# Layer 0 attention: queries projected in turned form for two chunks at once

## The chip, the cores and the metric

The kernel is one program on one core of a Trainium2 chip. The metric is device time in microseconds (us) of one execution, from the kernel's start to its end; lower is better. TensorE does the matmuls, VectorE (DVE) and ScalarE (ACT) the work between them, GpSimd (POOL) and SyncE (SP) the rest and the transfers.

## The reference

Two transformer layers. Only the attention of layer 0 is touched by the change:

```python
B, N, C = x.shape                       # 4, 1024, 512; H = 16 heads of 32; BLOCK = 64
qkv = (x @ Wqkv + bqkv).reshape(B, N, 3, H, hd)
...
def body(S, xs):
    qb, kb, vb = xs
    scores = jnp.einsum('bhid,bhjd->bhij', qb, kb) * intra_decay[None]
    o_intra = jnp.einsum('bhij,bhjd->bhid', scores, vb)
    o_inter = jnp.einsum('bhid,bhde->bhie', qb * q_decay[None, :, :, None], S)
    S_new = blk_decay[None, :, None, None] * S + jnp.einsum('bhjd,bhje->bhde', kb * k_decay[None, :, :, None], vb)
    return (S_new, o_intra + o_inter)
...
return out @ Wout + bout
```

A layer norm without weights stands ahead of it. After it come layer 0's feed-forward with ternary weights, then layer 1's attention and its gated feed-forward.

## The kernel before

The stage `layer0_attention` takes the 4096 tokens in 32 chunks of 128 (`CHUNKS`), the four sequences one behind the other, and carries one state of 32 x 32 for each head from chunk to chunk. The order of the work is written by hand: each engine runs a function `tick(t, p)` for t = -2 to 33, and tick t does different steps of neighbouring chunks. Engines meet only by counting semaphores; `need(engine, semaphore, count)` is a wait. TensorE and VectorE run ticks 4 to 29 in a hardware loop of two ticks each (`ticks`, L39), the other engines have all ticks written out.

In tick t TensorE (L473 to L547) does, in this order: the query projection of chunk t (`project(t, p, PQ)`, into bank `ps_q`); the turning of queries and keys of chunk t-1 by four 128 x 128 transposes each (`turn`, L461, into `ps_qt` and `ps_kt`); the key projection (`ps_k`); the turning of the normalised input of chunk t+1 (`ps_x`); the 32 small matmuls of the state update of chunk t-1 (L505); the value projection (`ps_v`); the 32 score matmuls of chunk t-1 (L519, four heads' rows side by side, into the banks `ps_q`, `ps_k`, `ps_qt`, `ps_kt`); the output projection of chunk t-2 (`ps_x`); and the 32 + 32 matmuls of the output of chunk t-1 (L538 from the state, L544 from the masked scores, into `ps_o`).

A projection is `three_pass` (L62): the input and the weights are each split into a high and a low part, and for each of four slices of 128 channels there are the products high-high, low-high and high-low, so 12 matmuls of 512 columns with 12 loads of a 128 x 128 stationary operand. In the projections of queries, keys and values the stationary operand is the turned input, `xt_hi` or `xt_lo`, and the moving one is the weights, so tokens come out on the partitions. That is why queries and keys have to be turned before the scores.

Around it, for queries: VectorE adds the bias along the free axis and copies to `qkv` (`evacuate`, L374); TensorE turns; ScalarE copies `ps_qt` to `qt` (L328); VectorE multiplies `ps_qt` with `q_decay` into `q_dec` (L394). VectorE's order in a tick is: evacuate queries, `q_dec`, layer norm statistics of chunk t+2 (L399), evacuate keys, L407, `xt_lo` (L411), evacuate values, `xn` (L420), four masks (L428), `s_sb` (L434), the state (L441, L447), `ot_lo` (L450). ScalarE's is: `qt`, `kt` (L330), `xt_hi` (L335), `ot_hi` (L345), and in ticks 2 to 9 two sums of 128 x 1024 (L348). POOL does the reciprocal roots (L274, L276), `k_dec` (L282) and in ticks 14 to 29 a ternary piece (L250 to L254). Ahead of tick 1 the weights are loaded and split: queries in tick -1, keys and values in tick 0 (L306 on ScalarE, L366 on VectorE).

## Time and profile before

| | us |
|---|---|
| median of 3 runs | 2955.7 |
| lowest, highest | 2954.99, 2957.23 |
| the profiled execution | 2957.25 |
| its span, first to last instruction | 2955.5 |
| mean granted TensorE clock | 0.987 of 2.4 GHz |
| TensorE matmuls busy | 2834.6 (96% of the span) |
| weight loads, VectorE, ScalarE, POOL busy | 1986.1, 1821.2, 1290.5, 1412.8 |

The stage in question ends at about 556 us of the span, and TensorE's matmul rows cover 99.75 us of each 100 us between 100 and 500 us in it. A matmul row begins where the matmul is issued and ends at a modelled end, so rows of neighbouring matmuls overlap; the pitch, from one start to the next, is what a matmul costs in a stream. A weight load has a row of its own (PEld) and runs beside the matmul ahead of it. Rows of a timeline merge repeated instructions ("x32").

### The profile page before, as it was taken

Reading aid. Unit: us, or ns where it says so; the run is one execution under the profiler, and the core shown is the slowest. Engines: PE = TensorE matmul, PEld = TensorE weight load, DVE = VectorE, ACT = ScalarE, POOL = GpSimd, SP = SyncE. Lnnn points to the kernel's source line nnn. Section 1 sums busy time; section 2 is a strip of 40 time slices with the busy share of each in tenths; the row PEclk is TensorE's granted clock in tenths of the full one; section 3 lists DMA queues with packets and bytes.
Section 4 is the critical chain, followed back from the end, with each engine's and each line's share of the span. In section 5 each row is a group of like instructions: output and inputs, shape, how many; then the busy total and the mean of one; then the engine's idle time right before and its main releaser. Section 6 shows DMA issues by size and latency. Waiting matters only on the chain. (4 is left out here: it accounts for less than half of the span.)

```text
span 2955.5 us, 54017 instructions
## 1 busy us (share of the span) xinstructions
PE 2834.6 (96%) x20928; PEld 1986.1 (67%) x20928; DVE 1821.2 (62%) x2691; ACT 1290.5 (44%) x2023; POOL 1412.8 (48%) x1000
## 2 busy tenths in 40 slices
PE   7999999799999997899999999999999799999999
PEld 5777777588888886555555555555554278888887
DVE  5556666577777764766666666666666734444444
ACT  3221111366666663455555555555555522222222
POOL 1014565123332322577777777777777622222222
PEclk9999999999999998899999999999999999999999
DMA  3221211122222224122222222222222232222221
GB/s 129 89 61 51 71 57 57 35 70 86 100 91 85 85 92 175 46 72 73 76 77 79 80 74 72 72 73 77 77 72 85 91 127 92 86 89 89 85 89 46
DMA packets 125581, 238.94 MB, mean 81 GB/s; under 512 B 13424, under 2 KB 48368, under 8 KB 125424
## 3 DMA queue, kind: packets, MB, share of 16 engines
q1 hardware_dynamic: 121904, 235.32, 23.8%
q8 instruction: 107, 1.75, 0.2%
q10 hardware_dynamic: 3520, 1.46, 0.2%
q14 instruction: 50, 0.41, 0.0%
HBM read 178.02 MB, written 58.72 MB: 80 GB/s over the span
## 5 line engine op out<-in xcount | busy, mean ns | idle before, releaser
L1355 DVE TENSOR_REDUCE l_attn_maxima<-l_attn_ps_max 128x2 f32<-128x1024 f32 x499 | 609.9, 1222 | 221.0 <-PE l_attn_ps_max L1479 216.9
L1326 POOL TENSOR_TENSOR l_attn_summed<-l_attn_summed,stage 128x1024 f32<-128x1024 f32 x248 | 585.5, 2394 | 37.0 <-ACT stage L1263 37.0
L1263 ACT ACTIVATE stage<-l_attn_ps_sc 128x1024 f32<-128x1024 f32 x512 | 497.7, 1029 | 149.8 <-PE l_attn_ps_sc L1466 148.6
L1326 POOL TENSOR_TENSOR l_attn_summed<-stage 128x1024 f32<-128x1024 f32 x124 | 293.7, 2391 | 240.8 <-ACT stage L1263 240.8
L1725 POOL TENSOR_TENSOR l_ffn_ht_lo<-stage,l_ffn_ht_hi 128x512 fp32r<-128x512 f32 x88 | 113.9, 1295 | 414.6 <-ACT l_ffn_ht_hi L1746 414.6
L62 PE MATMUL l_attn_ps_prep<-l_w_tile,l_x_tiles 128*128 128x384 f32 x1440 | 285.0, 346 | 1.7
L71 PE MATMUL l_ffn_ps_fc<-l_w_tile 128*128 128x512 f32 x1024 | 268.0, 405 | 6.7 <-DVE l_w_tile L871 5.0
L1489 PE MATMUL l_attn_ps_y<-stage,l_attn_v 128*32 128x512 f32 x2048 | 272.7, 605 | 1.1 <-ACT stage L1263 1.1
L62 PEld LDWEIGHTS l_attn_ps_prep<-l_w_tile,l_x_tiles 128*128 128x128 f32 x1440 | 246.9, 189 | 34.7 <-issue 14.8
L71 PEld LDWEIGHTS l_ffn_ps_fc<-l_w_tile 128*128 128x128 f32 x1024 | 184.5, 190 | 41.7 <-issue 5.5
L71 PE MATMUL l_ffn_ps_out<-l_ffn_t_proj,l_ffn_ht_hi 128*128 128x512 f32 x512 | 206.9, 404 | 0.0
L71 PE MATMUL l_ffn_ps_out<-l_ffn_t_proj,l_ffn_ht_lo 128*128 128x512 f32 x512 | 203.7, 398 | 0.0
L1210 ACT ACTIVATE l_attn_x_tok<-l_attn_ps_prep 128x256 f32<-128x256 f32 x120 | 46.1, 384 | 332.6 <-DVE l_attn_ps_prep L1344 332.6
L1817 PE MATMUL l_ffn_ps_gate<-l_x_tiles,l_w_tile 128*128 128x512 f32 x704 | 176.3, 393 | 3.5 <-PEq L956 3.5
L1817 PE MATMUL l_ffn_ps_up<-l_x_tiles,l_w_tile 128*128 128x512 f32 x704 | 174.1, 389 | 0.0
L689 POOL TENSOR_TENSOR l_ffn_gate<-l_ffn_gate,l_ffn_s_sb 128x512 f32<-128x512 f32 x32 | 41.2, 1287 | 251.9 <-DVE l_ffn_gate L828 251.9
L1776 DVE SCALAR_TENSOR_TENSOR stage<-l_ffn_ps_up,l_ffn_sc_up,stage 128x512 f32<-128x512 f32 x88 | 65.9, 748 | 148.2 <-PE l_ffn_ps_up L1817 132.4
L1817 PEld LDWEIGHTS l_ffn_ps_gate<-l_x_tiles,l_w_tile 128*128 128x128 f32 x704 | 133.0, 189 | 34.0 <-issue 4.9
L1466 PE MATMUL l_attn_ps_sc<-l_attn_max_t,l_attn_pick_max 32*128 32x512 f32 x1024 | 155.5, 390 | 0.0
L274 POOL TENSOR_TENSOR l_attn_rstd<-l_attn_mean_var,l_attn_ln_eps 128x1 f32<-128x1 f32 x32 | 6.1, 192 | 308.2 <-DVE l_attn_mean_var L407 308.2
L1817 PEld LDWEIGHTS l_ffn_ps_up<-l_x_tiles,l_w_tile 128*128 128x128 f32 x704 | 132.1, 188 | 27.6
L345 ACT ACTIVATE l_attn_ot_hi<-l_attn_ps_o 128x512 fp32r<-128x512 f32 x32 | 19.1, 598 | 284.5 <-PE l_attn_ps_o L544 284.5
(266 smaller groups left out, 6241.3 us busy)
## 6 DMA issues: line engine op xcount, KB each, us to landing
l_x_tiles<-xt_chunks SPq DMA_DIRECT2D x160, 512.0 KB, 4.1
xt_chunks<-l_w_tile SPq DMA_DIRECT2D x32, 512.0 KB, 4.6
l_attn_xin<-in_x SPq DMA_DIRECT2D x32, 256.0 KB, 4.2
l_attn_piece<-in_w_fcT SPq DMA_DIRECT2D x16, 512.0 KB, 4.0
s<-l_attn_s_sb SPq DMA_DIRECT2D x32, 256.0 KB, 2.1
l_attn_piece<-in_w_projT SPq DMA_DIRECT2D x16, 512.0 KB, 3.9
l_ffn_xa<-in_x SPq DMA_DIRECT2D x32, 256.0 KB, 2.6
l_ffn_xb<-in_x SPq DMA_DIRECT2D x32, 256.0 KB, 2.8
```

The source lines that it names most:

```text
L62: mm = pe.matmul(out, a(k), w(k), start=(n == 0), stop=(n == 3 * slices - 1))
L71: mm = pe.matmul(out, a(k), w(k), start=(first and k == ks[0] and n == 0), stop=(last and k == ks[-1] and n == 1))
L689: pool.tensor_tensor(gate[fb][:, :], gate[fb][:, :], s_sb[fb][:, :], ALU.mult).then_inc(mixed, 1)
L1210: act.activation(x_tok[c % 4][:, :, :], bank[:, 0:2, :], ACT.Copy)
L1263: act.activation(probs[kt % RING][:, hs, :], ps_sc[:, hs, :], ACT.Exp, scale=ATT_SCALE).then_inc(exp_done, 1)
L1326: pool.tensor_tensor(total[:, hs, :], old[:, hs, :], probs[kt % RING][:, hs, :], ALU.add).then_inc(added, 1)
L1355: dve.tensor_reduce(maxima[b][:, j, PAIR * hp:PAIR * hp + PAIR, half:half + 1], pair, AX.X, ALU.max).then_inc(max_read, 1)
L1466: mm = pe.matmul(ps_sc[:, h, :], lhs, rhs, start=(i == 0), stop=(i == 3), skip_group_check=True)
L1489: mm = pe.matmul(ps_y[head(h), :], v[b][:, kt, head(h)], probs[kt % RING][:, h, :], start=(kt == 0), stop=(kt == CPB - 1), skip_group_chec ...
L1725: pool.tensor_tensor(ht_lo[:, j, :], mixed[b][:, :], fp32(ht_hi[:, j, :]), ALU.subtract).then_inc(ht_lo_ready, 1)
L1776: dve.scalar_tensor_tensor(out=mixed[b][:, :], in0=ps_up[b][:, :], scalar=sc_up[:, j:j + 1], in1=gate[b][:, :], op0=ALU.mult, op1=ALU.mult ...
L1817: mm = pe.matmul(out_bank[:, :].rearrange("p (c n) -> p c n", n=P), w[:, k, P * j:P * j + P], x_tiles[:, :, half, k, :], start=(k == half ...
```

## The change

Queries are projected the other way round: the weights are the stationary operand (one group g of 128 channels, that is four heads) and the turned input of two chunks is the moving one (256 columns), so the queries come out turned, channels on the partitions. It is done in odd ticks, for chunks t-1 and t: `queries(half)` does two groups into one bank, `ps_q` for the first half and `ps_qt` for the second, 24 matmuls of 256 columns each. The turned inputs of both chunks lie side by side in one tensor (`xt_both`). The bias of a channel is now a value per partition: ScalarE adds it while it copies to `qt` (four activations of 128 x 256), VectorE adds it and multiplies with `q_decay` in one instruction (four of 128 x 256). `bias_col` is laid out on the host and loaded by one more small DMA on ScalarE's queue. The evacuation of queries to `qkv`, their turning and the semaphore `qt_turned` are gone; `qkv_ready` counts two for a chunk instead of three. TensorE's wait ahead of the value projection is for the values of the chunk before, and the wait for the keys' evacuation stands behind it. The waits of the scores for `qt`, `q_dec` and `kt` stand behind the value projection. VectorE's and TensorE's ticks are written out, without the hardware loop. The rest of the diff passes `bqkv_col` through.

```diff
@@ -115,12 +116,12 @@
         xn = two("xn", [P, DIM])
-        xt_hi, xt_lo = two("xt_hi", [P, KD, P], F32R), two("xt_lo", [P, KD, P], F32R)
+        xt_both = [sb(f"xt_{n}", [P, 2, KD, P], F32R) for n in ("hi", "lo")]
+        xt_hi, xt_lo = ([both[:, b, :, :] for b in range(2)] for both in xt_both)
         qkv = two("qkv", [P, QKV])
         k_dec = two("k_dec", [P, DIM])
-        q_dec = two("q_dec", [P, GROUPS, P])
+        q_dec, qt = sb("q_dec", [P, GROUPS, 2, P]), sb("qt", [P, GROUPS, 2, P])
         kt = two("kt", [P, GROUPS, P])
-        qt = two("qt", [P, GROUPS, P])
         masked = two("masked", [P, HPG, GROUPS, P])
...
@@ -153,9 +154,8 @@

-        sched = (-2, 4, CHUNKS - 2, CHUNKS + 1)
         PQ, PK, PV, PO = range(4)
-        proj_banks = [ps_q, ps_k, ps_v, ps_x]
+        proj_banks, q_banks = [ps_q, ps_k, ps_v, ps_x], [ps_q, ps_qt]

...
@@ -298,6 +298,7 @@
             act.dma_start(bias[:, :], bqkv.rearrange("(a n) -> a n", a=1).to_broadcast([P, QKV])).then_inc(bias_in, 16)
+            act.dma_start(bias_col[:, :], bqkv_col).then_inc(bias_in, 16)
             act.dma_start(bias_out[:, :], bout.rearrange("(a n) -> a n", a=1).to_broadcast([P, DIM])).then_inc(bias_in, 16)
...
@@ -315,6 +316,16 @@

+            def turned_queries(t):
+
+                need(act, score_done, t - 1)
+                if t == 1:
+                    act.wait_ge(bias_in, 48)
+                for g in range(GROUPS):
+                    need(act, proj_done[PQ], t + g // 2)
+                    act.activation(qt[:, g, :, :], q_banks[g // 2][:, 2 * (g % 2):2 * (g % 2) + 2, :], ACT.Identity,
+                                   bias=bias_col[:, g:g + 1]).then_inc(qt_ready, 1)
+
             def tick(t, p):
...
@@ -323,15 +334,15 @@
                 if live(c, CHUNKS):
+                    if c % 2 == 0:
+                        turned_queries(t)
                     need(act, score_done, c - 1)
-                    need(act, qt_turned, c + 1)
-                    act.activation(qt[b][:, :, :], ps_qt[:, :, :], ACT.Copy).then_inc(qt_ready, 1)
                     need(act, kt_turned, c + 1)
                     act.activation(kt[b][:, :, :], ps_kt[:, :, :], ACT.Copy).then_inc(kt_ready, 1)
                 c, b = t + 1, (p + 1) % 2
                 if live(c, CHUNKS):
                     need(act, x_turned, c + 1)
-                    need(act, qkv_ready, 3 * (c - 1))
+                    need(act, qkv_ready, 2 * (c - 1))
                     act.activation(xt_hi[b][:, :, :], ps_x[:, :, :], ACT.Copy).then_inc(xt_hi_ready, 1)
...
@@ -381,18 +392,16 @@
                     dve.memset(state[0][:, :, :], 0.0).then_inc(zeroed, 1)
-                    dve.wait_ge(bias_in, 32)
-                if live(t, CHUNKS):
-                    evacuate(t, p, PQ)
-                c, b = t - 1, (p + 1) % 2
-                if live(c, CHUNKS):
-
-                    if isinstance(t, int) and t == 1:
+                    dve.wait_ge(bias_in, 48)
+                if t % 2 and live(t, CHUNKS):
+                    if t == 1:
                         dve.wait_ge(decays, HEADS + GROUPS + 2)
-                    need(dve, qt_ready, c + 1)
-                    need(dve, o_done, c - 1)
-                    dve.tensor_tensor(q_dec[b][:, :, :], ps_qt[:, :, :], q_decay[:, :, :],
-                                      ALU.mult).then_inc(q_dec_ready, 1)
+                    need(dve, o_done, t - 1)
+                    for g in range(GROUPS):
+                        need(dve, qt_ready, GROUPS * (t // 2) + 2 * (g // 2) + 2)
+                        dve.scalar_tensor_tensor(out=q_dec[:, g, :, :], in0=q_banks[g // 2][:, 2 * (g % 2):2 * (g % 2) + 2, :],
+                                                 scalar=bias_col[:, g:g + 1], in1=q_decay[:, g:g + 1, :].to_broadcast([P, 2, P]),
+                                                 op0=ALU.add, op1=ALU.mult).then_inc(q_dec_ready, 1)
                 c = t + 2
...
@@ -452,7 +461,8 @@
                     dve.tensor_tensor(wo_lo[:, :, :], raw_o, fp32(wo_hi[:, :, :]), ALU.subtract).then_inc(w_lo_made, 1)
-            ticks(dve, *sched, tick)
+            for t in range(-2, CHUNKS + 2):
+                tick(t, t % 2)

...
@@ -469,24 +479,38 @@

+            def queries(half):
+
+                for g in (2 * half, 2 * half + 1):
+                    if half == 0 and g == 0:
+                        pe.wait_ge(w_lo_made, 2)
+                    n = 0
+                    for k in range(KD):
+                        for w, a in ((wq_hi, xt_both[0]), (wq_hi, xt_both[1]), (wq_lo, xt_both[0])):
+                            mm = pe.matmul(q_banks[half][:, 2 * (g % 2):2 * (g % 2) + 2, :], w[:, k, P * g:P * g + P], a[:, :, k, :],
+                                           start=(n == 0), stop=(n == 3 * KD - 1))
+                            n += 1
+                mm.then_inc(proj_done[PQ], 1)
+
             def tick(t, p):

                 q = (p + 1) % 2
                 if isinstance(t, int) and t == -1:
                     pe.wait_ge(made, 4)
+                if t % 2 and live(t, CHUNKS):
+                    need(pe, xt_lo_ready, t + 1)
+                    need(pe, xt_hi_ready, t + 1)
+                    for half in range(2):
+                        need(pe, masked_ready, HPG * (t - 2) + 2 * half + 1)
+                        queries(half)
+                c = t - 1
+                if live(c, CHUNKS):
+                    need(pe, masked_ready, HPG * (c - 1) + HPG)
+                    need(pe, qkv_ready, 2 * c + 1)
+                    turn(ps_kt, qkv[q][:, DIM:2 * DIM], kt_turned)
                 if live(t, CHUNKS):
                     need(pe, xt_lo_ready, t + 1)
                     need(pe, xt_hi_ready, t + 1)
-                    need(pe, masked_ready, HPG * (t - 2) + 1)
-                    project(t, p, PQ)
-                c = t - 1
-                if live(c, CHUNKS):
-                    need(pe, masked_ready, HPG * (c - 1) + HPG)
-                    need(pe, qkv_ready, 3 * c + 1)
-                    turn(ps_qt, qkv[q][:, 0:DIM], qt_turned)
-                    need(pe, qkv_ready, 3 * c + 2)
-                    turn(ps_kt, qkv[q][:, DIM:2 * DIM], kt_turned)
-                if live(t, CHUNKS):
                     need(pe, masked_ready, HPG * (t - 2) + 2)
...
@@ -497,7 +521,7 @@
                     need(pe, k_dec_ready, c + 1)
-                    need(pe, qkv_ready, 3 * c + 3)
+                    need(pe, qkv_ready, 2 * c + 2)
                     need(pe, state_ready, c)
...
@@ -506,17 +530,18 @@

-                    need(pe, qt_ready, c + 1)
-                    need(pe, q_dec_ready, c + 1)
+                if live(t, CHUNKS):
+                    need(pe, qkv_ready, 2 * t)
+                    project(t, p, PV)
+                    need(pe, qkv_ready, 2 * t + 1)
+                if live(c, CHUNKS):
+                    need(pe, qt_ready, GROUPS * (c // 2 + 1))
+                    need(pe, q_dec_ready, GROUPS * (c // 2 + 1))
                     need(pe, kt_ready, c + 1)
-                if live(t, CHUNKS):
-                    need(pe, qkv_ready, 3 * t + 2)
-                    project(t, p, PV)
-                if live(c, CHUNKS):
                     for g in range(GROUPS):
                         for h in range(HPG):
                             r = slice(HD * h, HD * h + HD)
-                            mm = pe.matmul(ps_score[h][:, g, :], kt[q][r, g, :], qt[q][r, g, :], start=True, stop=True, skip_group_check=True)
+                            mm = pe.matmul(ps_score[h][:, g, :], kt[q][r, g, :], qt[r, g, q, :], start=True, stop=True, skip_group_check=True)
                     mm.then_inc(score_done, 1)
...
@@ -544,7 +569,8 @@
                     mm.then_inc(o_done, 1)
-            ticks(pe, *sched, tick)
+            for t in range(-2, CHUNKS + 2):
+                tick(t, t % 2)

```

## Rows read from the trace of the kernel before

**Rows 1.** waits, 100 to 500 us: waiter <- waited for: us in total, times, longest

```profile
PEld l_attn_ps_v L62 <- DVE l_attn_qkv L374: 2.0, 12, 0.2
```

**Rows 2.** stretch 400 to 500 us: busy PE, PEld, DVE, ACT, POOL; granted clock; DMA

```profile
400.00:500.00 100.00, 99.75 (x1133) 79.05 (x1132) 69.25 (x97) 13.70 (x24) 57.80 (x36) 1.00 0.18 60
```

**Rows 3.** timeline of TensorE over one tick: start us, us, engine line operation

```profile
97.25 0.50 PE L62 MATMUL l_attn_ps_q<-l_attn_wqkv_hi,l_attn_xt_hi 128*128 128x512 f32 x1
97.59 0.40 PE L62 MATMUL l_attn_ps_q<-l_attn_wqkv_hi,l_attn_xt_lo 128*128 128x512 f32 x1
...
99.88 0.40 PE L62 MATMUL l_attn_ps_q<-l_attn_wqkv_lo,l_attn_xt_hi 128*128 128x512 f32 x1
100.12 0.60 PE L461 MATMUL l_attn_ps_qt<-l_attn_ident,l_attn_qkv 128*128 128x128 f32 x4
100.55 0.60 PE L461 MATMUL l_attn_ps_kt<-l_attn_ident,l_attn_qkv 128*128 128x128 f32 x4
100.91 0.48 PE L62 MATMUL l_attn_ps_k<-l_attn_wqkv_hi,l_attn_xt_hi 128*128 128x512 f32 x1
...
107.74 0.37 PE L519 MATMUL l_attn_ps_q<-l_attn_qt,l_attn_kt 32*128 32x128 f32 x1
```

**Rows 4.** timeline of ScalarE: `ot_hi` copies in ticks 1, 3 and 29

```profile
47.65 0.60 ACT L345 ACTIVATE l_attn_ot_hi<-l_attn_ps_o 128x512 fp32r<-128x512 f32 x1 [5.91 <-PE l_attn_ps_o L544]
...
80.85 0.60 ACT L345 ACTIVATE l_attn_ot_hi<-l_attn_ps_o 128x512 fp32r<-128x512 f32 x1 [9.02 <-PE l_attn_ps_o L544]
...
510.74 0.60 ACT L345 ACTIVATE l_attn_ot_hi<-l_attn_ps_o 128x512 fp32r<-128x512 f32 x1 [8.97 <-PE l_attn_ps_o L544]
```

**Rows 5.** timeline of TensorE in layer 1, the same twelve matmuls from two starts

```profile
1332.71 1.93 PE L62 MATMUL l_attn_ps_prep<-l_w_tile,l_x_tiles 128*128 128x384 f32 x10
...
1334.12 0.51 PE L62 MATMUL l_attn_ps_prep<-l_w_tile,l_x_tiles 128*128 128x384 f32 x2
```

**Rows 6.** timeline of the weight loads at the start of a projection

```profile
97.25 0.19 PEld L62 LDWEIGHTS l_attn_ps_q<-l_attn_wqkv_hi,l_attn_xt_hi 128*128 128x128 f32 x1 [0.20 <-issue]
97.36 0.19 PEld L62 LDWEIGHTS l_attn_ps_q<-l_attn_wqkv_hi,l_attn_xt_lo 128*128 128x128 f32 x1
```

**Rows 7.** timeline of TensorE, second and eighth score matmul into one bank

```profile
107.95 0.27 PE L519 MATMUL l_attn_ps_q<-l_attn_qt,l_attn_kt 32*128 32x128 f32 x1
...
108.62 0.27 PE L519 MATMUL l_attn_ps_q<-l_attn_qt,l_attn_kt 32*128 32x128 f32 x1
```

**Rows 8.** groups of instructions by form: xcount, busy us, mean ns, idle before

```profile
L1776 DVE SCALAR_TENSOR_TENSOR stage<-l_ffn_ps_up,l_ffn_sc_up,stage 128x512 f32<-128x512 f32 x88 | 65.9, 748 | 148.2 <-PE l_ffn_ps_up L1817 132.4 <-ACT stage L1741 15.8
...
L1210 ACT ACTIVATE l_attn_x_tok<-l_attn_ps_prep 128x256 f32<-128x256 f32 x120 | 46.1, 384 | 332.6 <-DVE l_attn_ps_prep L1344 332.6
```

**Rows 9.** timeline of TensorE at the start of the stage

```profile
20.34 0.50 PE L62 MATMUL l_attn_ps_k<-l_attn_wqkv_hi,l_attn_xt_hi 128*128 128x512 f32 x1
...
26.68 0.80 PE L62 MATMUL l_attn_ps_v<-l_attn_wqkv_hi,l_attn_xt_hi 128*128 128x512 f32 x1 [2.88 <-DVE l_attn_qkv L374]
...
31.97 0.63 PE L62 MATMUL l_attn_ps_q<-l_attn_wqkv_hi,l_attn_xt_hi 128*128 128x512 f32 x1
...
35.88 0.48 PE L62 MATMUL l_attn_ps_k<-l_attn_wqkv_hi,l_attn_xt_hi 128*128 128x512 f32 x1
```

**Rows 10.** TensorE from 24 to 26 us: us, busy us (instructions), granted clock, DMA

```profile
24.00:26.00 2.00, 0.00 (x0) 0.98 0.00 0
26.00:28.00 2.00, 1.32 (x3) 0.50 0.00 0
```

**Rows 11.** timeline of ScalarE at the start of the stage

```profile
10.88 2.00 ACT L306 ACTIVATE l_attn_wqkv_hi<-stage 128x1024 fp32r<-128x1024 f32 x2 [3.66 <-DMA stage<-in_Wqkv]
```

**Rows 12.** timeline of VectorE at the start of the stage

```profile
23.66 2.36 DVE L366 TENSOR_TENSOR l_attn_wqkv_lo<-stage,l_attn_wqkv_hi 128x1024 fp32r<-128x1024 f32 x2
```

**Rows 13.** waits in the last ticks of the stage, 527 to 556 us

```profile
PE l_attn_ps_q L519 <- DVE l_attn_q_dec L394: 0.7, 1, 0.7
...
PE l_attn_ps_v L62 <- DVE l_attn_qkv L374: 0.6, 1, 0.6
```

15 lines of the change are left out of this document (8 added, 7 removed).

## The prediction

> **What bounds the kernel now.** I read first the busy shares of the stage: between 400 and 500 us TensorE's matmuls cover 99.75 of 100 us at the full granted clock, 1.00 (2.4 GHz), VectorE 69, ScalarE 14 and POOL 58 [rows 2]. Then the waits: from 100 to 500 us the only wait of TensorE for another engine is 2.0 us in 12 ticks ahead of the value projection, of the sort that the change moves [rows 1]. So in the stage the time is the sum of what TensorE issues, and every microsecond taken from another engine is worth nothing by itself. Third, the timeline of TensorE over one tick gives the price of each of its steps as a distance between starts [rows 3]. Nothing behind the stage, some 2400 us, is touched.
>
> **What goes from TensorE, for two ticks.** A query projection takes 100.12 - 97.25 = 2.87 us [rows 3], two take 5.74. The turning of the queries takes 100.55 - 100.12 = 0.43 us [rows 3], two take 0.86. Together 6.60 us.
>
> **What comes.** 48 matmuls of 256 columns instead of 24 of 512, so the same columns, but twice the instructions and twice the loads. No matmul of 256 columns stands in the trace; the nearest are 512 and 384. At 512 the pitch is (99.88 - 97.59) / 10 = 0.229 us [rows 3]. At 384 it is (1334.12 - 1332.71) / 8 = 0.176 us, with loads of the same size and the same three-product order [rows 5]. The difference is 0.41 ns for a column, so 256 columns should have 0.176 - 128 x 0.00041 = 0.123 us; about 16 ns of it is paid for each matmul whatever its width. The other limit is the load: the second load of a projection begins 0.11 us after the first [rows 6], which is below 0.123, and in the scores, with loads of 128 columns too, the pitch in one bank is (108.62 - 107.95) / 6 = 0.112 us [rows 7]. So bounds are 0.112, and above 0.123 a load that isn't hidden (a rival, below). I take 0.123, since both rows of the same kind of matmul give it. One load is exposed at the start of the phase, 0.11 [rows 6]. The new phase takes 0.11 + 48 x 0.123 = 6.01 us. The even tick now begins with the turning of the keys, whose first load is exposed as the projection's was; between 0 and 0.11, I take 0.06.
>
> The rule of the Trainium skill on this (TensorE: Matmul & The Clock Gate, the part on packing small matmuls) says that a weight load overlaps matmuls in flight only where the row groups differ. That speaks against halving the width: 768 matmuls in 16 phases would each show their load. With the 0.11 us of [rows 6] that is 84 us more (rival 5). The trace disagrees: at 384 columns with full-height loads the pitch of 0.176 [rows 5] leaves 16 ns beside the columns themselves.
>
> A pair of ticks changes by 6.01 + 0.06 - 6.60 = -0.53 us. From tick 2 to tick 31 there are 15 pairs: **-8.0 us**.
>
> **Does anything late take it back?** The steps are now uneven: the odd tick has about 19.2 us, the even one 16.53 - 2.87 - 0.43 + 0.06 = 13.3; the mean before is (510.74 - 80.85) / 26 = 16.53 [rows 4]. In the even tick keys turn at once, so everything from there on stands to the end of the values as before; the scores begin 107.74 - 100.12 - 0.43 = 7.2 us after the start [rows 3]. What must be ready is `kt`, which ScalarE can copy as soon as the keys are turned; the output steps, which need the state and `ot_lo` of the tick before, come later still. The work of VectorE between values and masks keeps its distance to TensorE's steps in both kinds of tick, and TensorE doesn't wait for it now [rows 1]. In the odd tick the first half is there after 3.1 us, the second after 6.0. ScalarE's four activations of 128 x 256 cost 384 ns each [rows 8], 1.5 in all. VectorE's four instructions cost at most 748 ns each, the row for 128 x 512 of that operation [rows 8], so the last two end by about 6.0 + 0.8 + 2 x 0.75 = 8.3 us. Behind them in VectorE's queue stand the statistics (one pass of 128 x 512, so no more than 0.75 again) and the keys' evacuation, which can't begin before 6.0 + 0.4 + 2.8 = 9.2 us anyway. Behind that everything keeps its distance to the projections. The scores, which overwrite `ps_q` and `ps_qt`, begin at 6.0 + 7.2 = 13.2 us. ScalarE waits in the odd tick for both halves, and behind it stands only `kt`, which is turned later still. POOL's order and SP's are unchanged, with one `xin` and one store a tick; POOL has 58% [rows 2], and its piece of an odd tick ends in the even one about where it ended before, since it hangs on the keys. Price of all this: 0. If the cover failed, the later instruction's lateness would be paid once per pair, 15 times.
>
> The wait ahead of the values goes from the keys of this chunk to the values of the one before. Its 2.0 us in 12 ticks [rows 1] are 0.17 each; the same gap stands where no wait is named, so I credit 0, with 2.6 us (32 ticks at half that number of cases) as the other end.
>
> **Written-out ticks.** Ticks 2 and 3 are written out already, and take (80.85 - 47.65) / 2 = 16.60 us, against 16.53 in the loop [rows 4]. So there is no loop cost on TensorE to be gained. The bounds are 0 and 26 x 0.06 = +1.6 us; I take **+0.5**, as these two ticks are also the first with an output projection.
>
> **The start.** Tick 0 had the queries of chunk 0 under the split of the keys' weights. Now TensorE begins with keys at 20.34 [rows 9], without a warm engine. At the half clock a projection takes 31.97 - 26.68 = 5.3 us [rows 9], so it ends at 25.6 and the turning at about 26.5. The values' weights are ready at 23.66 + 2.36 = 26.0 [rows 12], and the wait for the keys' evacuation (which ended the 2.88 us of idling [rows 9]) is gone. Before, the clock was still 0.98 after more than 2 us without work and then fell to 0.50 [rows 10]; now TensorE has no such gap, so I take the values at full clock: 26.5 + 2.9 = 29.4, queries to 35.4, keys of tick 1 at 35.4 + 0.36 = 35.8, where they stood at 35.88 before [rows 3, 9]. Price **0**. If the values ran at half clock, it would be +2.4. The extra DMA issue on ScalarE's queue falls into the 3.66 us that it waits for the weights [rows 11].
>
> **The end.** Tick 32 had 0.7 us of waiting for `q_dec`, and tick 31 0.6 us for the keys' evacuation ahead of the values [rows 13]. `q_dec` is now ready a tick earlier, and the second wait is moved: **-1.2 us**, between 0 and -1.7 (with the 0.43 of the turning in tick 32).
>
> **The sum.** -8.0 + 0.5 + 0 - 1.2 = -8.7 us. The profiled execution took 2957.25 us, 1.55 more than the median of 2955.7; 2957.25 - 8.7 = 2948.5, or **2947.0** against the median. That is -0.29%. What a measurement of this kernel can tell from no change is about 0.2%, 5.9 us; so the forecast lies only 2.8 us beyond that line.
>
> **The rivals.** (1) The load isn't hidden under 256 columns, and the kernel gets slower. Place: the 48 matmuls of an odd tick. For it: a load's row is 0.19 us long [rows 6], more than the 0.107 us that 256 columns take at 2.4 GHz; its spacing of 0.11 us and the 256 columns differ by 3 ns only, so whatever is added to the load shows. Against it: 384 columns (0.16 us) already ran at 0.176 under loads of 0.19 us, and the scores at 0.112. Each ns of pitch costs 768 x 0.001 = 0.77 us. At 0.134 the gain is gone; from 0.142 the kernel is slower by over 0.2%. With a pitch of 0.15 it is 0.027 x 768 = +21 us: 2968. Chance 0.10. (2) The start stays at the half clock, or the written-out ticks cost their 1.6, or both: 2947.0 + 2.4 + 1.1 = 2950.5; and if a step of VectorE is late by 0.2 us in each pair as well, 2953.5. All of it is within 0.2%. Chance 0.26. (3) The pitch is 0.112 as in the scores, since the 16 ns belong to something else: 768 x 0.011 = -8.5 us: 2938.5. Chance 0.1. (4) The change doesn't do what it says, as the uneven ticks put a DVE or POOL step late and the even tick waits for the whole saving: about 2956, no change; the nearest step in the chain above, the keys' evacuation, has 0.1 us in VectorE's queue by the upper prices, but TensorE doesn't ask for it until the scores, 4 us later. Chance 0.05. (5) No load of a full-height operand overlaps a matmul: 768 loads of 0.11 us [rows 6] are +84 us, 3031. The pitch at 384 columns speaks against it; chance 0.01. (It is the rule of the Trainium skill, TensorE: Matmul & The Clock Gate, given above.)
>
> **How the numbers follow.** The forecast has 0.48. Faster by over 0.2%: the forecast and (3), 0.58. Within: (2) and (4), 0.31. Slower: (1) and (5), 0.11. The range takes in (3) and (2) and half of (4), and leaves out (1) and (5): 2938 to 2956.
>
> **What would show it.** A pitch of 0.123 in the new matmuls; 6.0 us from the first query matmul to the keys' turning; ticks of 13.3 and 19.2 us; no new wait of TensorE in the waits view between 100 and 500 us; the keys of tick 1 near 35.8 us and a granted clock of 1.00 after 30 us. The forecast is wrong if the pitch differs by more than 4 ns, or if one engine's name appears ahead of scores or outputs in every pair.

## The result and the profile after

| | before | after |
|---|---|---|
| median of 7 runs, us | 2955.9 | 2946.23 |
| lowest, highest | 2954.99, 2959.03 | 2944.26, 2947.07 |
| the profiled execution | 2957.25 | 2945.08 |
| its span | 2955.5 | 2943.3 |

The ratio is 0.9965, with a 95% interval from 0.9955 to 0.9975: faster by 9.7 us between the medians, where the forecast said 8.7. The two profiled executions are 12.2 us apart, and it is in them that the steps can be checked. So the forecast's sum was 1 us short of the medians, and 3.5 us short of the traces that its steps are about.

First the stretch from 400 to 500 us of the changed kernel, as in [rows 2] (busy PE, PEld, DVE, ACT, POOL; granted clock; DMA), then its waits from 100 to 500 us (waiter <- waited for: us in total, times, longest):

```profile
400.00:500.00 100.00, 100.00 (x1245) 81.37 (x1244) 53.18 (x100) 15.50 (x30) 61.74 (x38) 1.00 0.19 63
```

```profile
DVE l_attn_q_dec L402 <- ACT l_attn_qt L326: 55.8, 25, 2.7
...
ACT l_attn_qt L326 <- PE l_attn_ps_q L490: 24.9, 12, 2.5
...
PEld l_attn_ps_q L544 <- issue: 9.1, 25, 0.4
```

TensorE is covered as fully as before, with more loads, and VectorE has 16 us less to do in 100. The waits are all of the others for TensorE, or along the chain of the queries on ScalarE and VectorE; TensorE's own waits are for "issue" alone, and the row of [rows 1] is gone. In these 400 us the time is the sum of what TensorE issues.

The timeline of TensorE in one odd tick and the head of the even tick behind it (start us, us, engine line operation), against [rows 3]:

```profile
286.85 0.39 PE L490 MATMUL l_attn_ps_q<-l_attn_xt_hi,l_attn_wqkv_hi 128*128 128x256 f32 x1
287.08 0.28 PE L490 MATMUL l_attn_ps_q<-l_attn_xt_lo,l_attn_wqkv_hi 128*128 128x256 f32 x1
...
292.49 0.28 PE L490 MATMUL l_attn_ps_qt<-l_attn_xt_hi,l_attn_wqkv_lo 128*128 128x256 f32 x1
292.61 0.60 PE L471 MATMUL l_attn_ps_kt<-l_attn_ident,l_attn_qkv 128*128 128x128 f32 x4
292.97 0.48 PE L62 MATMUL l_attn_ps_k<-l_attn_wqkv_hi,l_attn_xt_hi 128*128 128x512 f32 x1
293.28 0.39 PE L62 MATMUL l_attn_ps_k<-l_attn_wqkv_hi,l_attn_xt_lo 128*128 128x512 f32 x1
...
295.62 0.40 PE L62 MATMUL l_attn_ps_k<-l_attn_wqkv_lo,l_attn_xt_hi 128*128 128x512 f32 x1
...
296.38 0.46 PE L529 MATMUL l_attn_ps_state<-l_attn_qkv,l_attn_k_dec 128*32 128x32 f32 x32
296.77 0.50 PE L62 MATMUL l_attn_ps_v<-l_attn_wqkv_hi,l_attn_xt_hi 128*128 128x512 f32 x1
...
305.88 0.66 PE L471 MATMUL l_attn_ps_kt<-l_attn_ident,l_attn_qkv 128*128 128x128 f32 x4
306.29 0.48 PE L62 MATMUL l_attn_ps_k<-l_attn_wqkv_hi,l_attn_xt_hi 128*128 128x512 f32 x1
```

Four numbers come out of it. The pitch of the new matmuls is (292.49 - 287.08) / 46 = 0.118 us. The query phase takes 292.61 - 286.85 = 5.76 us. Turning the keys takes 0.36 us in the odd tick and 0.41 in the even one, where its first load is exposed. And the keys' matmuls of 512 columns, which the change doesn't touch, have a pitch of (295.62 - 293.28) / 10 = 0.234 us, where [rows 3] had 0.229. From the state update to the values there are now 0.39 us; in the kernel before it was, in ticks 3 and 4 (and with VectorE's evacuation of the keys of tick 4):

```profile
87.72 0.46 PE L505 MATMUL l_attn_ps_state<-l_attn_qkv,l_attn_k_dec 128*32 128x32 f32 x32
88.21 0.50 PE L62 MATMUL l_attn_ps_v<-l_attn_wqkv_hi,l_attn_xt_hi 128*128 128x512 f32 x1
...
104.03 0.69 DVE L374 TENSOR_TENSOR l_attn_qkv<-l_attn_ps_k,l_attn_bias 128x512 f32<-128x512 f32 x1 [1.30 <-PE l_attn_ps_k L62]
...
104.26 0.46 PE L505 MATMUL l_attn_ps_state<-l_attn_qkv,l_attn_k_dec 128*32 128x32 f32 x32
104.78 0.50 PE L62 MATMUL l_attn_ps_v<-l_attn_wqkv_hi,l_attn_xt_hi 128*128 128x512 f32 x1
```

that is 0.49 and 0.52 in turn, 0.505 on average over ticks 3 to 29.

The row of VectorE says what set this spacing. The evacuation of the keys, for which the values wait in the kernel before, ends at 104.03 + 0.69 = 104.72 us, and the values begin 0.06 behind it. Over ticks 4 to 29 that distance is 0.052 to 0.054 us every time, although the evacuation ends now 0.43 and now 0.46 us after the start of the state update. So the values were started by the end of the evacuation in every tick, and not only in the 12 that the waits view names. In the changed kernel's odd tick above, the evacuation ends at 296.15 + 0.69 = 296.84 us (its row stands with the experiment on the cover, below), 0.07 after the values have begun.

ScalarE's `ot_hi` copies, ticks 1, 3, 4 and 29 as in [rows 4]:

```profile
47.19 0.60 ACT L356 ACTIVATE l_attn_ot_hi<-l_attn_ps_o 128x512 fp32r<-128x512 f32 x1 [5.78 <-PE l_attn_ps_o L569]
...
79.54 0.60 ACT L356 ACTIVATE l_attn_ot_hi<-l_attn_ps_o 128x512 fp32r<-128x512 f32 x1 [8.93 <-PE l_attn_ps_o L569]
92.87 0.60 ACT L356 ACTIVATE l_attn_ot_hi<-l_attn_ps_o 128x512 fp32r<-128x512 f32 x1 [8.94 <-PE l_attn_ps_o L569]
...
500.14 0.60 ACT L356 ACTIVATE l_attn_ot_hi<-l_attn_ps_o 128x512 fp32r<-128x512 f32 x1 [8.93 <-PE l_attn_ps_o L569]
```

The even tick takes 92.87 - 79.54 = 13.33 us and a pair (500.14 - 79.54) / 13 = 32.35, against 2 x 16.534 = 33.07 from [rows 4]: -0.72 us a pair. The stage, by these copies:

| | before | after | difference |
|---|---|---|---|
| `ot_hi` of tick 1 | 47.65 | 47.19 | -0.46 |
| ticks 2 to 29, 14 pairs | 463.09 | 452.95 | -10.14 |
| ticks 30 and 31 | 33.14 | 31.90 | -1.24 |
| tick 32 | 8.28 | 7.60 | -0.68 |
| `ot_hi` of tick 32 | 552.16 | 539.64 | -12.52 |

From there to the end of the span the kernel takes 2403.3 us before and 2403.7 after.

### The profile page after: what moved, and what is told of

It reads as the page before. It is cut to its first block and busy times, and to the rows that moved or that the text cites. A ratio compares the mean times of both kernels' runs of the same rounds, so it can differ in the third digit from the quotient of the medians.

```text
span 2943.3 us, 54254 instructions
## 1 busy us (share of the span) xinstructions
PE 2823.0 (96%) x21184; PEld 1989.3 (68%) x21184; DVE 1768.6 (60%) x2691; ACT 1299.8 (44%) x2055; POOL 1416.0 (48%) x1000
## 3 DMA queue, kind: packets, MB, share of 16 engines
q8 instruction: 145, 2.38, 0.3%
## 5 line engine op out<-in xcount | busy, mean ns | idle before, releaser
L356 ACT ACTIVATE l_attn_ot_hi<-l_attn_ps_o 128x512 fp32r<-128x512 f32 x32 | 19.2, 600 | 282.7 <-PE l_attn_ps_o L569 282.7
```

## The experiments

Means of a pitch or of a spacing below are taken over the stage from 60 to 520 us. Times are medians, each with the kernel before measured beside it.

**Is the load hidden, and what is its price?** Each query matmul of the changed kernel is cut into two of 128 columns (96 loads instead of 48, the same columns).

```diff
-                    for k in range(KD):
-                        for w, a in ((wq_hi, xt_both[0]), ...):
-                            mm = pe.matmul(q_banks[half][:, 2 * (g % 2):2 * (g % 2) + 2, :], w[...], a[:, :, k, :], ...)
+                    for b in range(2):
+                        for k in range(KD):
+                            for w, a in ((wq_hi, xt_both[0]), ...):
+                                mm = pe.matmul(q_banks[half][:, 2 * (g % 2) + b, :], w[...], a[:, b, k, :], ...)
```

> The changed kernel with each query matmul of 256 columns made two of 128, one for each chunk, so with twice the loads: what the turned projection costs without taking two chunks at once. If the load of 128 columns sets a floor of 0.11 us under each matmul, a phase goes from 48 x 0.118 = 5.7 to 96 x 0.112 = 10.8 us, x 16 = +81 us: 3027. If width alone counts (53 + 11 ns), 96 x 0.064 = 6.1 us and +8 us: 2954. My theory is the floor.

Measured once: 3024.83 us, 78.6 above the changed kernel. Its timeline of TensorE over one query phase:

```profile
289.33 0.33 PE L491 MATMUL l_attn_ps_q<-l_attn_xt_hi,l_attn_wqkv_hi 128*128 128x128 f32 x1
289.49 0.28 PE L491 MATMUL l_attn_ps_q<-l_attn_xt_lo,l_attn_wqkv_hi 128*128 128x128 f32 x1
...
299.99 0.28 PE L491 MATMUL l_attn_ps_qt<-l_attn_xt_hi,l_attn_wqkv_lo 128*128 128x128 f32 x1
300.10 0.62 PE L471 MATMUL l_attn_ps_kt<-l_attn_ident,l_attn_qkv 128*128 128x128 f32 x4
```

The pitch is (299.99 - 289.49) / 94 = 0.112 us, twice the 0.053 that 128 columns take at 2.4 GHz, and the phase has 10.77 us instead of 5.76: 16 x 5.01 = 80 us, nearly all of what was measured. So the load of 128 columns sets a floor of 0.112 us, the value of the scores' pitch [rows 7], and what 256 columns take at 2.4 GHz (0.107 us) lies just under it.

**A table of pitches.** A kernel of its own with nothing of the layers in it (its output is a copy of the input): runs of 24 matmuls in the same form, 128 x 128 loads, over widths and over the addresses of the two operands. `stat_a` to `stat_h` (loaded) and `mov_a` to `mov_h` (moving) stand at 0, 32, ... 224 mod 256 bytes.

```diff
+            for n in (512, 256):
+                for m in MOV:
+                    for s in STAT:
+                        run(s, m, n)          # 24 matmuls stat[s] x mov[m][:, 0:n] into one bank
+            for s, m in (("b", "b"), ("d", "b"), ("a", "a")):
+                for n in (128, 192, 256, 320, 384, 448, 512):
+                    run(s, m, n)
+            for cols in (32, 64, 96, 128):    # narrower loads
+                for n in (128, 256):
+                    run("b", "b", n, cols)
```

> A kernel of its own that computes nothing of the reference (it copies x to the output): runs of 24 matmuls in fp32r with a 128 x 128 load each, nothing else on TensorE or beside it, over tiles whose addresses differ in steps of 32 bytes: 8 places of the stationary tile x 8 of the moving one at 512 and at 256 columns, then widths from 128 to 512 at three pairs of places, then narrower loads. Theory 'two readers' (the 5 ns of the shift come from how the addresses of load and moving operand stand to each other): the pitch changes with the place of the stationary tile, by about 5 ns between 32 and 96. Theory 'neighbours' (they come from collisions with other engines): no difference between places in this kernel. On width: if a fixed 11 to 16 ns is paid, 256 gives 0.118 to 0.123 and 384 0.171 to 0.176; if the load sets a floor, the pitch stops falling at 0.107 to 0.112 below 256 columns.

The timeline of TensorE in it; the pitch is the distance to the next run's start over 24:

```profile
67.04 5.77 PE L59 MATMUL bank<-mov_b,stat_a 128*128 128x512 f32 x24
72.64 5.64 PE L59 MATMUL bank<-mov_b,stat_b 128*128 128x512 f32 x24
78.12 5.75 PE L59 MATMUL bank<-mov_b,stat_c 128*128 128x512 f32 x24
...
106.12 5.67 PE L59 MATMUL bank<-mov_b,stat_h 128*128 128x512 f32 x24
111.63 5.66 PE L59 MATMUL bank<-mov_c,stat_a 128*128 128x512 f32 x24
```

With both operands at the same address mod 256 (72.64) it is 5.48 / 24 = 0.2283 us; with the load 64 bytes below the moving tile (106.12) 5.51 / 24 = 0.2296; otherwise (67.04) 5.60 / 24 = 0.2333. All 64 pairs fall into these three classes: 0.227 to 0.228, 0.229 to 0.230, and 0.232 to 0.234. At 256 columns the order isn't the same: about 0.1196 at equal addresses, 0.1175 to 0.118 with the load 64 bytes below. Over the widths, equal addresses: 128 columns 0.112 (between starts inside a run), 192 0.113, 256 0.121, 320 0.147, 384 0.173, 448 0.206, 512 0.229. With loads of 32 or 64 columns, 128 columns take 0.060 and 256 columns 0.114. So the floor belongs to the load's width, and above the floor, with loads of 128 columns, a matmul costs its columns at 2.4 GHz and 11 to 20 ns. The table stands on one execution, but each pitch is a mean over 24 matmuls.

**Is it the address that slowed the other matmuls?** `bias_col` takes 64 bytes of each partition, and it is allocated ahead of the turned inputs, so these moved from 160 mod 256, where the weights are, to 224. The kernel before, with nothing but an unused tile of 64 bytes in that place:

```diff
         bias = sb("bias", [P, QKV])
+        shift = sb("shift", [P, 16])
```

> The kernel before with an unused tile of 64 bytes per partition behind the bias, so that xt, ot, qkv and all later tiles lie where the changed kernel has them; the loop and the order are as before. Theory 'address': pitch of 512-column matmuls 0.233 instead of 0.228, 48 x 0.005 = 0.24 us a tick, x 31 = +7.4 us, 2963. Theory 'code': no difference, 2956 +- 1.

Measured: 2961.06 us against 2955.83, ratio 1.0018 (1.0008 to 1.0027). The mean pitches of the 512-column matmuls of keys, queries, values and output are 0.2333, 0.2331, 0.2330 and 0.2330, where the kernel before has 0.2277, 0.2288, 0.2308 and 0.2288. A tick takes 16.717 us instead of 16.534. An unused tile of 64 bytes costs 5.2 us (7.4 were expected, with all 48 matmuls 5 ns slower; there are 44 pitches, and three of the four kinds stood at 0.2288 or more already). The rival, that the written-out code slows them, fell with the run of the written-out ticks below: its pitches are 0.2292, 0.2307, 0.2287 and 0.2287 for keys, values, queries and output.

Then the changed kernel with `bias_col` padded, first to 128 bytes and then to 256:

```diff
-        bias_col = sb("bias_col", [P, 3 * KD])
+        bias_col = sb("bias_col", [P, 32])
```

> The changed kernel with bias_col given 128 bytes per partition instead of 48 (which take 64), so that the tiles behind it are shifted by 128 bytes instead of 64. Theory 'address': the 512-column pitch falls from 0.233 back to 0.228: 36 x 0.005 x 31 = -5.6 us, 2940.6; if the 256-column pitch falls by 5 ns too, -3.8 us more, 2937. Theory 'code': no difference from the changed kernel, 2946 +- 1.

```diff
-        bias_col = sb("bias_col", [P, 3 * KD])
+        bias_col = sb("bias_col", [P, 64])
```

> The changed kernel with bias_col padded to 256 bytes, so that the weights and the moving tiles of layer 0's attention stand at the same address mod 256 again, as they did before the change (the padded columns are never read). Theory (the relation of the two addresses sets the pitch): the 512-column matmuls go from 0.233 back to 0.2285 us, 72 of them in a pair of ticks, -0.34 us; the 256-column ones from 0.118 to 0.1196, 48 in a pair, +0.09; so -0.25 us in a pair, and over 15.5 pairs -3.9 us: 2942.3, with odd and even ticks of about 18.95 and 13.15 us. Rival (the pitch of 0.233 comes with the changed code, whatever the addresses): both pitches stay, 2946.2.

With 128 bytes: 2945.33 us (ratio 0.9964, 0.9950 to 0.9978), pitches 0.2318 and 0.1185. The expected gain of 5.6 us or more didn't come: the inputs then stand at 32 mod 256, a place that the table gives 0.232 and 0.118 for, and I had not worked the address out. With 256 bytes they stand at 160 again: 2942.95 us (ratio 0.9959, 0.9945 to 0.9972). ScalarE's `ot_hi` copies in it:

```profile
79.16 0.60 ACT L356 ACTIVATE l_attn_ot_hi<-l_attn_ps_o 128x512 fp32r<-128x512 f32 x1 [8.87 <-PE l_attn_ps_o L569]
...
497.84 0.60 ACT L356 ACTIVATE l_attn_ot_hi<-l_attn_ps_o 128x512 fp32r<-128x512 f32 x1 [8.87 <-PE l_attn_ps_o L569]
```

A pair takes (497.84 - 79.16) / 13 = 32.21 us instead of 32.35, -0.15, where I expected -0.25: the 512-column matmuls came back to 0.2298 on average and not to 0.2285, and the new ones went from 0.118 to 0.120, as the table says. The spans differ by 2.3 us. The medians' intervals overlap, so in the changed kernel the padding is shown by the trace; in the kernel before, the shift is shown by the time too.

**The written-out ticks and the wait.** Two parts of the change on the kernel before, each by itself and both together, and one undone in the changed kernel. Written out alone:

```diff
-            ticks(dve, *sched, tick)
+            for t in range(-2, CHUNKS + 2):
+                tick(t, t % 2)
...
-            ticks(pe, *sched, tick)
+            for t in range(-2, CHUNKS + 2):
+                tick(t, t % 2)
```

> The kernel before with TensorE's and VectorE's ticks written out, nothing else. In the changed kernel every 512-column matmul of the stage has a pitch of 0.233 us where it was 0.228 before. Theory 'code' (straight-line code feeds TensorE more slowly): pitch 0.233 in ticks 4 to 29, 48 matmuls x 0.005 x 26 ticks = +6 us, 2962. Theory 'address' (the 64 bytes by which the new bias_col tile shifts all tiles behind it): pitch stays 0.228, time 2956 +- 1. The prediction's own step: 0 to +1.6 us, taken as +0.5.

The wait alone:

```diff
                 if live(t, CHUNKS):
-                    need(pe, qkv_ready, 3 * t + 2)
+                    need(pe, qkv_ready, 3 * t)
                     project(t, p, PV)
+                    need(pe, qkv_ready, 3 * t + 2)
```

> The kernel before with one wait moved: ahead of the value projection TensorE waits for the values of the chunk before (3t), and the wait for this chunk's keys (3t + 2) stands behind the projection. The prediction gave this 0, with -2.6 us as the other end. From the changed kernel's trace, where the state's first matmul stands 0.39 us ahead of the first value matmul against 0.52 before, I now expect 0.13 x 31 = -4 us and 0.5 in tick 31: 2951.4.

Both, that is the last two diffs together:

> The kernel before with TensorE's and VectorE's ticks written out and with the values' wait moved: two parts of the change without its queries. Written out alone, the spacing from the statistics to the values was 0.61 us instead of 0.50, and that was the whole 0.08 us by which the ticks were longer. Theory (the written-out cost sits in this one wait, and moving the wait takes it away): spacing 0.39, ticks of 16.43 us as with the moved wait alone, and 2952.3, 3.6 below before. Rival (the written-out ticks cost 0.08 us wherever): ticks of 16.52 and 2954.7.

And the changed kernel with the old wait:

```diff
-                    need(pe, qkv_ready, 2 * t)
+                    need(pe, qkv_ready, 2 * t + 1)
                     project(t, p, PV)
-                    need(pe, qkv_ready, 2 * t + 1)
```

> The changed kernel with the wait ahead of the values put back: they wait for the tile of the keys' evacuation (2t+1), and not for 2t, as in the kernel before. Theory (the moved wait is worth what the spacing between statistics and values shrank by, 0.52 to 0.39 us): +0.13 us in each of 32 ticks, +4.2 us: 2950.4. Rival (what the prediction said: the wait has ended before the values come, so moving it is worth nothing): 2946.2.

| | us | ratio to before | state update to values | a tick |
|---|---|---|---|---|
| before | 2955.8 | | 0.505 | 16.534 |
| written out | 2957.3 | 1.0005 (0.9995 to 1.0015) | 0.606 | 16.615 |
| wait moved | 2952.32 | 0.9988 (0.9979 to 0.9998) | 0.388 | 16.446 |
| both | 2949.78 | 0.9978 (0.9969 to 0.9987) | 0.389 | 16.447 |
| changed kernel, old wait | 2950.61 | 0.9983 (0.9974 to 0.9992) | 0.515 | 16.30 |
| changed kernel | 2946.23 | 0.9965 (0.9955 to 0.9975) | 0.388 | 16.177 |

The spacing as it stands in the timelines, with VectorE's evacuation of the keys, written out alone, then both parts:

```profile
70.02 0.69 DVE L374 TENSOR_TENSOR l_attn_qkv<-l_attn_ps_k,l_attn_bias 128x512 f32<-128x512 f32 x1 [1.31 <-PE l_attn_ps_k L62]
...
70.25 0.46 PE L506 MATMUL l_attn_ps_state<-l_attn_qkv,l_attn_k_dec 128*32 128x32 f32 x32
70.86 0.47 PE L62 MATMUL l_attn_ps_v<-l_attn_wqkv_hi,l_attn_xt_hi 128*128 128x512 f32 x1
```

```profile
315.63 0.69 DVE L374 TENSOR_TENSOR l_attn_qkv<-l_attn_ps_k,l_attn_bias 128x512 f32<-128x512 f32 x1 [1.30 <-PE l_attn_ps_k L62]
...
315.87 0.46 PE L506 MATMUL l_attn_ps_state<-l_attn_qkv,l_attn_k_dec 128*32 128x32 f32 x32
316.25 0.50 PE L62 MATMUL l_attn_ps_v<-l_attn_wqkv_hi,l_attn_xt_hi 128*128 128x512 f32 x1
```

Writing the ticks out costs 0.08 us a tick by the trace (26 x 0.08 = 2.1, above my bound of 1.6; the medians are 1.5 apart, and their interval takes in no change). It stands in this one spacing: the values begin 70.86 - 70.71 = 0.15 us after the end of the keys' evacuation, in every tick, where it was 0.053 in the loop. Why the start takes longer there is open; in the changed kernel with the old wait, which is written out too, it is 0.055. With the wait moved nothing of it is left.

The moved wait takes 0.12 us out of the spacing in every tick of the kernel before, whether or not a wait is named there. With it the values begin 0.39 us after the state update (0.48 in one tick of the run with both), before the evacuation has ended (316.25 against 315.63 + 0.69 = 316.32); with the old wait they begin behind its end, in the kernel before and in the changed one. So the gap was a true wait for VectorE, too short to be named in half of the ticks. It isn't the price of the wait as an instruction: a wait for the values of the chunk before, whose event has long come, stands in the same place now. The tick gains only 0.09. In the run with both parts the values' own pitch went from 0.2308 to 0.2326 us (11 pitches); with the wait alone it didn't, and 0.035 us went into the step from the last output matmuls to the next queries. Undoing the move in the changed kernel costs 4.4 us, where the spacing alone makes 32 x 0.13 = 4.1.

"Both" came out 2.5 us below what I expected: in the tick as forecast (16.447 against 16.43), so the rest isn't in the ticks. The start of the stage differs between the two profiled executions of kernels with the moved wait. The first value matmuls, wait moved, then both:

```profile
26.20 0.50 PE L62 MATMUL l_attn_ps_v<-l_attn_wqkv_hi,l_attn_xt_hi 128*128 128x512 f32 x1 [2.28 <-DVE l_attn_wqkv_lo L366]
26.54 0.40 PE L62 MATMUL l_attn_ps_v<-l_attn_wqkv_hi,l_attn_xt_lo 128*128 128x512 f32 x1
```

```profile
26.36 0.79 PE L62 MATMUL l_attn_ps_v<-l_attn_wqkv_hi,l_attn_xt_hi 128*128 128x512 f32 x1 [2.25 <-DVE l_attn_wqkv_lo L366]
26.95 0.63 PE L62 MATMUL l_attn_ps_v<-l_attn_wqkv_hi,l_attn_xt_lo 128*128 128x512 f32 x1
```

After the same idle time, 2.3 us, one ran at the full rate (granted clock 1.00) and the other at half for seven matmuls (granted clock 0.50 from 26.5 to 29 us), and its first `ot_hi` stands 1.6 us later. Each of the two profiled executions lies at an end of its kernel's runs (2950.05 is the fastest of ten of the one, 2953.41 all but the slowest of eleven of the other). That the spread of these medians is this clock is likely and not shown, since only profiled executions have a trace.

**Does the cover on VectorE and ScalarE hold?** In the changed kernel ScalarE's four query copies are done twice, and VectorE gets one more instruction of 128 x 128 for each group:

```diff
                 for g in range(GROUPS):
                     need(act, proj_done[PQ], t + g // 2)
+                    act.activation(again[:, g, :, :], q_banks[g // 2][...], ACT.Identity, bias=bias_col[:, g:g + 1])
...
+                        dve.scalar_tensor_tensor(out=again_dec[:, g, :], in0=q_banks[g // 2][:, 2 * (g % 2), :], ...)
```

> The changed kernel with each of ScalarE's four copies of queries done twice (the first into a spare tile) and one more instruction of 128 x 128 on VectorE ahead of each of its four: some 1.7 us more on ScalarE and 1.2 us on VectorE in each odd tick. The prediction's step 'nothing late takes it back': no change, 2946 +- 1, as the scores ask for both 5 us later. If the cover is thinner than that: up to 2 us x 16 = +32 us, 2978.

Measured: 2943.73 us (ratio 0.9960, 0.9946 to 0.9974), no loss against the changed kernel, and the same ticks (16.177 us). The median lies 2.5 us below that of the changed kernel although the ticks are the same and the work is more; so 2 us between medians of a few runs show nothing by themselves, and at that size the traces have to decide. VectorE's timeline in an odd tick, first of the changed kernel, then of this one:

```profile
290.99 0.88 DVE L402 SCALAR_TENSOR_TENSOR l_attn_q_dec<-l_attn_ps_q,l_attn_bias_col,l_attn_q_decay 128x256 f32<-128x256 f32 x2 [2.67 <-ACT l_attn_qt L326]
293.69 0.87 DVE L402 SCALAR_TENSOR_TENSOR l_attn_q_dec<-l_attn_ps_qt,l_attn_bias_col,l_attn_q_decay 128x256 f32<-128x256 f32 x2 [1.83 <-ACT l_attn_qt L326]
...
296.15 0.69 DVE L385 TENSOR_TENSOR l_attn_qkv<-l_attn_ps_k,l_attn_bias 128x512 f32<-128x512 f32 x1 [0.99 <-PE l_attn_ps_k L62]
```

```profile
295.69 0.68 DVE L413 BATCH_NORM_STATS2 l_attn_stats<-l_attn_xin 128x6 f32<-128x512 f32 x1
296.41 0.69 DVE L388 TENSOR_TENSOR l_attn_qkv<-l_attn_ps_k,l_attn_bias 128x512 f32<-128x512 f32 x1
```

The longer chain used up the 0.99 us by which VectorE was early for the keys, and pushed their evacuation back by 0.26. TensorE asks for it some 3 us later, behind the values, and didn't notice. With the wait in its old place it would have asked ahead of the values, without this cover.

**What bounds the start, and a version that is faster than both.** To the padded kernel are added 80 throwaway transposes on TensorE while it waits for the first weights, and VectorE's split of the values' weights goes ahead of the layer norm statistics of tick 0, which wait for their tile until 23.2 us; in a second version the transposes alone.

```diff
                 if isinstance(t, int) and t == -1:
                     pe.wait_ge(made, 4)
...
+                if t == -1:
+                    for n in range(80):
+                        pe.transpose(ps_o[:, n % 4, :], ident[:, :], ident[:, :])
```

```diff
+                if isinstance(t, int) and t == 0:
+                    split(PV)
                 c = t + 2
                 if live(c, CHUNKS):
...
-                if isinstance(t, int) and t == 0:
-                    split(PV)
```

> The kernel of the run before, and in it TensorE is given 80 throwaway 128x128 transposes while it waits for the first weights, and VectorE splits the values' weights ahead of the first statistics. Theory (the keys of tick 0 run at a pitch of 0.427 us because the clock is low after the wait, and the start is bound by TensorE from there): keys at 0.23, 2 to 2.5 us earlier from the values on, so 2940 where the run before has 2942.3. Rival (the start is bound by VectorE's splitting of the weights and ScalarE's loads): the values wait for VectorE and the first outputs stay where they are, no difference to the run before.

> The padded kernel with the 80 throwaway transposes, but with VectorE's order as it was: first the statistics, which wait until 23.2 us for their tile, and then the splitting of the values' weights, which ends at 26.3. Theory (the start is bound twice, by TensorE's clock and by this splitting, and either alone is worth next to nothing): keys at a pitch of 0.23 us, but the values wait for the splitting and start near 26.4, 0.1 to 0.3 us earlier than in the padded kernel: 2942.7. Rival (the clock alone set the start): values near 24, 2940.3.

Both edits: 2940.31 us (2939.63 to 2943.12), ratio 0.9951 (0.9937 to 0.9965). The transposes alone: 2943.28, ratio 0.9954 (0.9941 to 0.9968), beside 2942.95 for the padded kernel. TensorE's timeline at the start, of the changed kernel and then with both edits:

```profile
20.96 0.76 PE L62 MATMUL l_attn_ps_k<-l_attn_wqkv_hi,l_attn_xt_hi 128*128 128x512 f32 x1 [12.25 <-DVE l_attn_wqkv_lo L377]
21.52 0.63 PE L62 MATMUL l_attn_ps_k<-l_attn_wqkv_hi,l_attn_xt_lo 128*128 128x512 f32 x1
21.95 0.63 PE L62 MATMUL l_attn_ps_k<-l_attn_wqkv_lo,l_attn_xt_hi 128*128 128x512 f32 x1
...
26.56 0.50 PE L62 MATMUL l_attn_ps_v<-l_attn_wqkv_hi,l_attn_xt_hi 128*128 128x512 f32 x1 [0.21 <-DVE l_attn_wqkv_lo L377]
```

```profile
20.65 0.47 PE L62 MATMUL l_attn_ps_k<-l_attn_wqkv_hi,l_attn_xt_hi 128*128 128x512 f32 x1 [0.85 <-DVE l_attn_wqkv_lo L377]
...
23.85 0.48 PE L62 MATMUL l_attn_ps_v<-l_attn_wqkv_hi,l_attn_xt_hi 128*128 128x512 f32 x1
```

After 12.25 us without work the keys run at a pitch of 0.43 us, 512 columns at 1.2 GHz; behind the transposes they run at 0.23, and the values start 2.7 us earlier than in the changed kernel. Against the padded kernel the first `ot_hi` comes 2.5 us earlier (44.43 and 46.96 us), as much as the spans differ (2938.5 and 2941.0) and about as much as the medians (2.6, with intervals that overlap).

With the transposes alone, the expected keys at 0.23 came only in part:

```profile
21.59 0.47 PE L62 MATMUL l_attn_ps_k<-l_attn_wqkv_hi,l_attn_xt_hi 128*128 128x512 f32 x1 [2.38 <-DVE l_attn_wqkv_lo L377]
...
22.69 0.63 PE L62 MATMUL l_attn_ps_k<-l_attn_wqkv_hi,l_attn_xt_lo 128*128 128x512 f32 x1
...
27.09 0.50 PE L62 MATMUL l_attn_ps_v<-l_attn_wqkv_hi,l_attn_xt_hi 128*128 128x512 f32 x1 [0.49 <-DVE l_attn_wqkv_lo L377]
```

The whole start lies 0.7 us later in this execution than in the padded kernel's, TensorE had idled 2.38 us behind the transposes, and after four matmuls of the keys the rate fell to half (granted clock 0.50 from 22.5 to 25.8 us). So this run isn't the clean test that was meant. It does show that the full clock alone would not have helped: VectorE's split, from 24.68 to 27.04 us here, holds the values until 27.09, and faster keys would only have waited longer for it. The other half, the split moved without the transposes, was not run; from the changed kernel's rows I estimate that it would give at most 0.45 us, since the turning that starts at 25.75 takes 0.36 and the values start at 26.56. That two things end at nearly the same time at the start, and only taking away both gives much, rests on the one run and on this estimate. Against the kernel before each of these versions is faster beyond doubt.

## Why the prediction was right, and where it was wrong

The direction and the place were right: faster, in the stage alone, with TensorE bound throughout and no wait in the place of the work removed. That the size came out within 1 us is luck: two terms were too small and one was left out, and they cancel. In us for a pair of ticks:

| term | forecast | measured |
|---|---|---|
| query phase against 6.60 | -0.59 | -0.84 |
| even tick's exposed load | +0.06 | +0.05 |
| state update to values, twice | 0 | -0.23 |
| matmuls of 512 columns, 66 pitches | 0 | +0.28 |
| sum | -0.53 | -0.74 |
| from the pairs' lengths | | -0.72 |

- **The query phase** is the step that missed by its own test ("the forecast is wrong if the pitch differs by more than 4 ns"): 0.118 us and not 0.123, 5.76 us and not 6.01. The slope of 0.41 ns a column was nearly right (the table has 0.42 between 384 and 256). The level was not: the row at 384 columns, from layer 1, stands 2.5 ns above the table's 0.1735, and the changed kernel's loads lie 64 bytes below the moving tiles, where the table has 0.118 for 256 columns and not 0.120. The bounds, 0.112 and 0.123, held it. What it was worth: 15 x 0.25 = 3.8 us.
- **The load is hidden** (rivals 1 and 5 fell). The margin was as thin as the prediction said: the floor of the load is 0.112 us, that of 256 columns 0.107. The rule of the Trainium skill that stood against the change (TensorE: Matmul & The Clock Gate, on packing small matmuls) isn't borne out by this trace: the 0.118 us with full-height loads leaves no room for a load of 0.11 beside the 0.107 of the columns. What the same page states in its step-by-step part, that a load into the background weight buffer is also pulled ahead of matmuls in flight, fits these rows. Rival 3's 0.112 wasn't reached either; the table gives it to 128 and 192 columns alone.
- **The moved wait** was credited 0, on the reason that the gap stands where no wait is named. That reason was wrong: TensorE did wait for the keys' evacuation in every tick, named or not, since the values began 0.053 us behind its end each time. The prediction read a short total in the waits view as almost no wait. Moving it took 0.12 us out of every tick and was worth 15 x 0.23 = 3.5 us, outside the other end of 2.6 that I gave it.
- **The 512-column matmuls** weren't in the sum at all. The prediction went through what each engine does and took the rest of the tick as it was, and a new tile of 48 bytes shifted all later tiles: +0.28 x 15 = 4.2 us. It is the one term that went against the change.
- **Written out**: +0.5 forecast. By itself it costs 2.1 us by the trace, more than the bound, but only behind the wait that the change moves; in the changed kernel the terms above account for the pair within 0.02 us and leave nothing to it.
- **The start**: 0 forecast, -0.46 measured. The keys did run at half rate, the values at full (the half clock of rival 2 didn't come), the queries began at 29.46 and the keys of tick 1 at 35.47, where I put 29.4 and 35.8. The one thing that I had hidden and wasn't: ScalarE's first split begins at 11.44 us instead of 10.88 [rows 11], and the keys at 20.96 instead of 20.34 [rows 9]; the extra issue of 1.29 us is a likely cause and was not tried alone.
- **The end**: -1.2 forecast. Ticks 30 and 31 gave 1.24, of which 0.72 is the pair's, and tick 32 0.68: -1.2.
- **Nothing late** (rival 4): the odd tick takes 19.02 us and the even one 13.33, forecast 19.2 and 13.3. VectorE's new instructions take 0.48 us each, ScalarE's 0.47 (0.38 was taken from [rows 8]; with 4 us to the scores that made no matter).

Together: 15 x -0.72 - 0.5 - 1.2 = -12.5 us by the trace, against -8.7. The 3.8 us of the pitch and the 3.5 of the wait were missed on one side, the 4.2 of the addresses on the other.

## What to carry to other kernels

Where one engine is full, price a change by the distance between its starts for every kind of instruction in the stage, the untouched ones too: a new buffer moves the tiles behind it, and here 64 bytes were worth 5 us. A matmul of 256 columns hides a load of 128 columns and one of 128 doesn't, so the transposed form pays with two chunks side by side and was 79 us dearer with one. A wait that is too short to be named can still set the pace of a full engine: here the values began 0.05 us after the end of the keys' evacuation in every tick, and asking for it one projection later was worth 4 us. Compare the start of the waiting instruction with the end of what it waits for, tick by tick, and not only the totals of the waits view.

## What the runs showed of the hardware that I had not expected

- The pitch of back-to-back fp32r matmuls with a new load each depends on the addresses of both operands mod 256 bytes: 0.228 us at equal addresses, 0.230 with the load 64 bytes below the moving tile, 0.233 otherwise (512 columns). Why is open. In the kernels something else moves the pitch too: the values, at equal addresses each time, have 0.231 before, 0.229 with the wait moved and 0.233 with the wait moved and the ticks written out.
- A load of 128 columns sets a floor of 0.112 us, one of 32 or 64 columns a floor of 0.060 or less.
- A matmul can begin 0.053 us after the end of the VectorE instruction that it waits for; in the run with the ticks written out alone it was 0.145 in every tick. Why is open.
- After 2.3 us of idling TensorE ran on at full rate in one execution and at half rate for some 3 us in another. In the changed kernel's start the granted clock's column says 1.00 in all stretches from 20 to 26 us, where the pitch of 0.43 says half rate. That trace has no clock record before 25.09 us, which is where the pitch falls; ahead of the first record the column shows 1.00, and the pitch is the surer sign.
